# Moving the query/key splits and the LayerNorm normalisation of the third and fourth tile off VectorE, in a decoder layer

## The edit

For the third and fourth tile (index 2 and 3, `LATE = 2`), ScalarE copies a projection from PSUM to the low half of `stage` (a new step "qk out"), and GpSimd makes the split from there in four operations: it multiplies by 4096 with a negative sign, adds, subtracts and subtracts again. It uses the first half of the tile's slot of `xin` as scratch. Each of the first three operations is followed by a wait on its own semaphore. The PSUM bank of a projection is free after the copy. The normalisation "ln apply" of these two tiles goes to GpSimd as well. The tables that give out PSUM banks account the projection's bank to ScalarE with 550 instead of 1400 ns. Tiles 0 and 1 are unchanged.

```diff
+LATE = 2
...
-            steps += [("qk", j, k), ("split", j, k + 1), ("store", j, k + 1)]
+            steps += [("qk", j, k), ("qk out", j, k + 1), ("split", j, k + 1), ("store", j, k + 1)]
...
-            held[EMPTIED_BY[name][0], n, a] = b
+            held["qk out" if name == "qk" and n >= LATE else EMPTIED_BY[name][0], n, a] = b
...
-            engine = [g for s, g in EMPTIED_BY.values() if s == name][0]
+            engine = "act" if name == "qk out" else [g for s, g in EMPTIED_BY.values() if s == name][0]
...
         @block.gpsimd
...
+            def link(ins):
+                links[0] += 1
+                ins.then_inc(pool_own, 1)
+                pool.wait_ge(pool_own, links[0])
...
+                elif name == "ln apply" and n >= LATE:
+                    pool.wait_ge(rstd1, n + 1)
+                    for s in range(SUBS):
+                        pool.tensor_scalar(xin[:, n % 2, s, :], xin[:, n % 2, s, :], mv1[:, n % 2, s, 0:1],
+                                           rs1[:, n % 2, s:s + 1], ALU.subtract, ALU.mult).then_inc(n1, 1)
...
+                elif name == "split" and n >= LATE:
+                    i = 2 * CH * n + a
+                    high, low = stage[:, i % STAGE, 0, :], stage[:, i % STAGE, 1, :]
+                    both = xin[:, n % 2, 0:2, :].rearrange("p s d -> p (s d)")
+                    pool.wait_ge(qk_copied, 2 * CH * (n - LATE) + a + 1)
+                    link(pool.tensor_scalar(high, low, float(-HIGH_BITS), None, ALU.mult))
+                    link(pool.tensor_tensor(both, low, high, ALU.add))
+                    link(pool.tensor_tensor(high, both, high, ALU.subtract))
+                    pool.tensor_tensor(low, low, high, ALU.subtract).then_inc(qk_split, 1)
...
         @block.scalar
...
+                elif name == "qk out":
+                    i = 2 * CH * n + a
+                    act.wait_ge(qk_psum, i + 1)
+                    act.wait_ge(stored[i % STAGE], 16 * (i // STAGE))
+                    act.activation(stage[:, i % STAGE, 1, :], bank_of("qk", n, a), ACT.Copy).then_inc(qk_copied, 1)
...
         @block.vector
...
-                elif name == "ln apply":
+                elif name == "ln apply" and n < LATE:
...
-                elif name == "split":
+                elif name == "split" and n < LATE:
...
         @block.tensor
...
+                elif user == "qk" and i >= LATE:
+                    pe.wait_ge(qk_copied, 2 * CH * (i - LATE) + b + 1)
```

More of the change, by code:

```diff
@@ L284 @@
          "gT": 800, "down": 1400, "columns": 1600, "gates": 1000, "shift": 300, "scores": 400, "scan": 250}
-EMPTYING = {"modulate": 800, "split": 1400, "v out": 600, "y": 700, "yT out": 400, "x1": 1000, "hT out": 900,
+EMPTYING = {"modulate": 800, "qk out": 550, "split": 1400, "v out": 600, "y": 700, "yT out": 400, "x1": 1000, "hT out": 900,
             "route out": 300, "gated": 900, "gT out": 500, "out": 450}
@@ L489, in decoder_layer @@
         own = sem("own")
+        pool_own = sem("pool_own")
         sil_th = sem("sil_th")
@@ L504, in decoder_layer @@
         qk_psum = sem("qk_psum")
+        qk_copied = sem("qk_copied")
         qk_split = sem("qk_split")
@@ L673, in _ @@
         def _(pool):
+            links = [0]
+            def link(ins):
+                links[0] += 1
+                ins.then_inc(pool_own, 1)
+                pool.wait_ge(pool_own, links[0])
             pool.memset(stage[:, 0, 0, :], 0.0).then_inc(cold, 1)
```

## What the kernel has to compute

```python
h = layernorm(x) * (1 + ca) + sa
q, k, v = split(h @ W_qkv, 3)                 # 16 heads of 16
a = softmax(q @ k.T / 4 + alibi + causal)     # per head, 2048 x 2048
x = x + ga * ((a @ v) @ W_o)
h = layernorm(x) * (1 + cb) + sb
x = x + gb * ffn(h, G, gate_w, up_w, down_w, lora_A, lora_B)
```

## The kernel as it stood

| | |
|---|---|
| time, median of 3 runs | 652.07 us (648.71 to 656.3) |
| the profiled execution's own time | 653.26 us |
| its span in the profile | 651.5 us |
| TensorE busy (PE) | 589.4 us, 90% |
| VectorE busy (DVE) | 441.5 us, 68% |
| ScalarE busy (ACT) | 358.3 us, 55% |
| GpSimd busy (POOL) | 54.9 us, 8% |
| chain that ended last | PE 61%, DVE 13%, ACT 3%, issue 2%, POOL 2% |

### One profiled run, no edit

One profiled execution on the slowest core, in us unless ns is written; L12 is line 12 of the kernel. 1 busy time (PEld: TensorE's weight loads), 2 busy tenths in 40 slices (PEclk: granted clock), 3 DMA queues, 4 the chain that ended last, 5 costly groups with the idle time before them and its releaser, 6 DMA issues.

```text
span 651.5 us, 13967 instructions
## 1 busy us (share of the span) xinstructions
PE 589.4 (90%) x5424; PEld 288.8 (44%) x5424; DVE 441.5 (68%) x756; ACT 358.3 (55%) x754; POOL 54.9 (8%) x85
## 2 busy tenths in 40 slices
PE   7786859988999998799999999999999999998977
PEld 4444535444445444344444444344444444443454
DVE  2573736878685778987887888777678877831145
ACT  1102323345544654366677677677767676767732
POOL 1000000301010101001001001001001010101042
PEclk7886759998999999799999999999999999998999
DMA  6726735333262611010010010010010000000010
GB/s 192 161 87 88 225 86 158 123 88 90 65 185 40 116 32 36 1 44 2 10 36 3 10 36 2 2 43 3 3 44 2 18 1 19 2 13 7 9 34 32
DMA packets 22911, 34.99 MB, mean 54 GB/s; under 512 B 3800, under 2 KB 10840, under 8 KB 22712
## 3 DMA queue, kind: packets, MB, share of 16 engines
q1 hardware_dynamic: 20940, 31.73, 18.3%
q10 hardware_dynamic: 1908, 2.38, 2.1%
HBM read 23.34 MB, written 11.80 MB: 54 GB/s over the span
## 4 chain that ended last, share of the span: by engine, by line
PE 61%; DVE 13%; ACT 3%; issue 2%; POOL 2%; DVEq 0%; ACTq 0%
PE bank L1116 18%; PE bank L1096 12%; PE bank L1069 9%; DVE part_max L878 8%; PE bank L1176 4%; PE bank L1194 4%; PE bank L1091 3%; ACT probs L754 2%; PE bank L1150 2%; PE bank L1065 2%; PE bank L1132 1%; PE bank L1166 1%; PE bank L1187 1%; PE bank L1040 1%; PE bank L1030 1%
## 5 line engine op out<-in xcount | busy, mean ns | idle before, releaser
L754 ACT ACTIVATE probs<-bank 128x512 f32<-128x512 f32 (+1 forms) x576 | 297.5, 573 | 155.4 <-PE bank L1096 145.8
L878 DVE TENSOR_REDUCE part_max<-bank 128x2 f32<-128x1024 f32 (+3 forms) x302 | 315.8, 1069 | 93.6 <-PE bank L1069 91.8
L1116 PE MATMUL bank<-probs,vt 128*17 128x256 f32 (+1 forms) x2432 | 177.6, 370 | 2.5 <-ACT yT_sb L777 2.4
L1096 PE MATMUL bank<-qaug,kaug 54*128 54x512 f32 (+3 forms) x640 | 147.8, 463 | 2.5 <-DVE part_max L878 1.4
L1069 PE MATMUL bank<-kaug,qaug 52*128 52x512 f32 (+3 forms) x640 | 134.3, 424 | 15.4 <-DMA qaug<-qk_parts 6.7
L1096 PEld LDWEIGHTS bank<-qaug,kaug 54*128 54x128 f32 x640 | 62.9, 191 | 70.9 <-issue 41.0
L1069 PEld LDWEIGHTS bank<-kaug,qaug 52*128 52x128 f32 x640 | 65.6, 195 | 29.5 <-issue 11.6
L1116 PEld LDWEIGHTS bank<-probs,vt 128*17 128x17 f32 x2432 | 42.5, 96 | 74.7 <-issue 52.5
L1091 PE MATMUL bank<-halves_sb 64*128 64x128 bf16 x512 | 38.3, 229 | 12.9 <-DMA qaug<-shift_rows 7.0
L1065 PE MATMUL bank<-halves_sb 64*128 64x128 bf16 x512 | 38.8, 230 | 10.3 <-DVE part_max L878 7.0
L1091 PEld LDWEIGHTS bank<-halves_sb 64*128 64x128 bf16 x512 | 15.5, 97 | 51.8 <-issue 23.9
(11 more groups left out here) (124 smaller groups left out, 426.8 us busy)
## 6 DMA issues: line engine op xcount, KB each, us to landing
qk_parts<-stage SPq DMA_DIRECT2D x16, 512.0 KB, 3.3
kaug<-qk_parts SPq DMA_DIRECT2D x42, 128.0 KB, 4.0
qaug<-qk_parts SPq DMA_DIRECT2D x72, 64.0 KB
work_sb<-x SPq DMA_DIRECT2D x14, 128.0 KB, 2.2
out<-work_sb SPq DMA_DIRECT2D x14, 128.0 KB, 1.8
xin<-x SPq DMA_DIRECT2D x3, 512.0 KB, 4.2
vt<-wmod SPq DMA_DIRECT2D x2, 512.0 KB, 4.3
wqkv_sb<-wqkv SPq DMA_DIRECT2D x1, 768.0 KB, 7.7
```

Source lines behind the costliest of these rows:

```text
L754: act.activation(probs[:, at + par, 0:w], bank[:, BANK["scores", m + par, 0], 0:w], ACT.Exp, scale=SCALE).then_inc(exp_done, 1)
L878: ins = dve.tensor_reduce(part_max[:, n % 2, :, SUBS * pr + s, c], bank[:, first:first + 2, 0:w], AX.X, ALU.max)
L1096: ins = pe.matmul(bank[:, BANK[name, m + par, 0], col:col + w], kaug[rows, 2 * g + pr, TOK * kb:TOK * (kb + 1)], qaug[rows, 2 * g + pr, TO ...
L1116: ins = pe.matmul(bank[32 * hh:32 * hh + VC, ACC, query:query + w], vt[:, kb, GROUP * g + hh, :], probs[:, GROUP * (chunk % RING_CHUNKS) + ...
```

## Timing with the edit

Run time went up by 0.63%.

The changed kernel takes 658.50 us (median of 20 runs, 652.01 to 665.20); the kernel before 656.12 us (20 runs, 648.71 to 659.47). The ratio is 1.0063 with a 95% interval of 1.0037 to 1.0089, so the change costs about 4 us (2.4 to 5.8). The 652.07 us of the first three runs of the kernel before lay low among its twenty. The profiled execution of the changed kernel took 658.81 us, with a span of 657.0 us.

The account below looks back on a forecast made before the run. No single engine was taken as the bound from about 110 to 195 us: TensorE walks in order, held by VectorE. Gains of 4.1 and 1.5 us less 1.5 us of cost, about 4 us, gave 648.0 us, range 639.0 to 657.0.

Parts of the forecast that it names:

- TensorE's in-order walk, held by VectorE: From about 110 to 195 us, TensorE goes through its steps in order and waits for VectorE to empty PSUM banks.
- 4.1 us of VectorE's 14.3 us on the path: Eight splits and eight normalised blocks leave VectorE, 14.3 us; three splits on the chain, 4.1 us, are the likely gain.
- 1.5 us more for banks that are free sooner: Perhaps 1.5 us more gain, as TensorE gets the projection's bank sooner and scans are reduced earlier.
- the 5.6 us: The whole forecast gain: 4.1 us from work leaving VectorE and 1.5 us from earlier banks and scan reductions.
- the step that failed: Each tile's normalisation on GpSimd, and FFN hand-offs queued behind a split there, should cost about 1.5 us in all.
- 4.9 us forecast: Length of one tile's normalisation on GpSimd, at 1.23 us a block, where VectorE took 1.6 us.
- The ScalarE copies it priced at 573 ns: Eight added copies on a half idle ScalarE, each like an exponential of the same shape, 573 ns.
- The strongest way to a slower kernel: Beside the fourth tile's projections, TensorE waits for two FFN hand-offs behind whole GpSimd splits, 12 us: about 660 us.

## Afterwards

### Why the prediction was wrong

The prediction was 648 us, 4 us faster, with 639 to 657 us as the range; the kernel is about 4 us slower, at 658.5 us.

**Main cause.** Two costs came with the move to GpSimd, together 7.6 us, give or take 3 (a ratio of 1.0063 with both and of 0.9947 with neither), against a gain of 3.5 us. One is the normalisation of the fourth tile, which takes 4.85 us on GpSimd instead of 1.38 on VectorE, between the tile's statistics and TensorE's transposes; TensorE stood still for 2.9 us. The other is that GpSimd's operations on two tensors hold VectorE: five VectorE operations ended about 1 us late, four of them at the very end of a GpSimd operation and the fifth with its rest still to do after it, and TensorE waited for the row maxima behind them, for 1.1 and 1.4 us, and ran at 1.2 GHz for a while after each of these waits. With both costs taken away (normalisation back on VectorE, and GpSimd's split made of operations that read one tensor, which leaves the split itself out) the kernel took 649.63 us against 654.29 for the kernel before on that chip. With the normalisation alone put back the ratio was 1.0033, with the one-tensor operations alone 1.0050: either cost by itself eats the gain. The traces say the same of the 640 matmuls from 119 us on, beside the moved steps: they took 78.13 us before, 84.30 us after the change, 81.06 and 80.61 us with one of the two costs taken away, and 76.97 us with both.

**Waits and clock.** Of the 6.2 us by which these matmuls took longer, TensorE's idle time is 1.7 us (from 7.51 to 9.16). The other 4.5 us are the same matmuls running longer: TensorE's granted clock, in the mean, was 0.90 of 2.4 GHz in place of 0.98, and a projection, most of it at 1.2 GHz, took 3.13 us instead of 1.72. The prediction had no term for the clock.

**What bounds the stretch.** The prediction took TensorE's in-order walk, held by VectorE, as the bound from 110 to 195 us. That was right in the main: nearly all of the difference between the two traces arises between 119 and 197 us, and the waits that went (1.8 us) or shrank (2.4 to 1.7 us) were for row maxima on VectorE. It left out that a stretch held by waits can be lengthened by TensorE's clock as well.

**The gain.** It put 4.1 us of VectorE's 14.3 us on the path, and 1.5 us more for banks that are free sooner. The kernel with neither cost gained 3.5 us (1.2 to 5.8), and 1.2 us between 119 and 197 us in its one trace. So the 5.6 us are at the upper edge of what was measured, and probably too much: the wait of 2.4 us became one of 1.7, since the fourth tile's statistics, which stayed on VectorE, still stand ahead of the row maximum.

**The costs: the step that failed.** It put the normalisation and the FFN's hand-offs that queue on GpSimd at "about 1.5 us in all". In its place stood costs of 7.6 us, give or take 3, for two reasons.

- The normalisation was costed well in length (4.9 us forecast, 4.85 measured), but its price fits only the old schedule. There the transposes began 2.65 us after the normalisation was done, which would have hidden all but 0.8 of the 3.5 us extra; with the normalisation alone on GpSimd, and the splits where they were, the wait was indeed only 0.7 us. With the splits gone from VectorE, TensorE reached the transposes earlier relative to the statistics (3.3 us after them instead of 5.2) and waited for 2.9 us. The gain in front of a slower step turned into a wait at it. The price of this by the traces is 3.6 us.
- That a busy GpSimd lengthens VectorE's operations was not in the sum at all; by the traces it costs 4.1 us. It could be seen in the trace of before: there a VectorE operation on 16 numbers a partition took 0.66 us instead of 0.18, on VectorE's timeline

```profile
127.30 0.66 DVE L893 TENSOR_TENSOR shift<-neg_max,shift 128x16 f32<-128x16 f32 x1
```

beside the last of GpSimd's two-tensor operations on the weights (the second of these two ends at 127.92 us, the VectorE operation at 127.95):

```profile
126.51 1.41 POOL L695 TENSOR_TENSOR w_down_sb<-w_down_sb,yT_sb 128x256 f32<-128x256 f32 x2
```

The mean of such a group hides it, the longest of the group shows it.

The Trainium skill has this in "SBUF — State Buffer", section "Who interferes with whom": a VectorE instruction with two SBUF inputs contends with a GpSimd instruction that reads SBUF, as do copies and tensor-scalar operations in the modes that use both ports, and whichever is first holds the pair for the whole instruction. The traces agree where GpSimd reads two tensors (four of the five ends within 0.03 us of each other; which was first cannot be told for one of them, where the two began 0.02 us apart), and disagree where it reads one: there the VectorE operation took 0.37 us and ended 0.86 us ahead of GpSimd's.

The ScalarE copies it priced at 573 ns, as exponentials of the same shape. That is the mean over two shapes; one of 128x512 took 597 ns, and so did the copies. The sum does not hang on it.

**The strongest way to a slower kernel.** It named TensorE waiting for FFN hand-offs behind whole splits on GpSimd, 12 us. That did not happen: the waits for these hand-offs are the same in both traces (1.6 and 2.3 us in sum), and only with the longer one-tensor splits was there one more, of 0.5 us. The outcome, 658.5 us, is near the 660 us that it gave, but by another way: the nearness is luck.

**The range.** Its middle rested on 652.07 us, the median of three runs; over 20 runs the kernel before took 656.12 us, and single runs of one kernel lie over 10 us apart. This alone puts the same forecast 4 us too low, and with it the range, which the result missed by 1.5 us; that the kernel became slower and not faster is not owed to it.

**What stays open.** No run changed TensorE's clock by itself, and each kernel has one trace. The fall from 124.5 to 131.3 us, after a wait of 1.1 us, came again with the normalisation put back, and in none of the four kernels without GpSimd's two-tensor splits. The fall after the wait of 1.4 us did not come again with the normalisation put back, though the wait did. So the traces tie the lower clock to the waits, but they do not say how much of it another execution would show. The ScalarE copies and the new bank assignment were not tried apart either; with both costs gone they leave a faster kernel. The waits of the third tile's moved steps, ahead of 119 us, were not read apart: there the two traces end up level.

### What to carry to other kernels

Moving work to GpSimd is not free for VectorE: while GpSimd read two tensors here, some of VectorE's own operations on SBUF data waited for its end, so look for the longest of each group of small VectorE operations and for its neighbour on GpSimd. Move only what nobody waits for next: a step between statistics and the matmul that needs them cost most of its extra length here (2.9 of 3.5 us) once the engine ahead of it got faster. Price a slower step against the schedule that the change makes, not against the slack of the old one. And count TensorE's busy time and granted clock beside its waits: here the same matmuls running longer were 4.5 of 6.2 us.

### What the runs showed of the hardware

- GpSimd's two-tensor operations of 1.27 us held four small VectorE operations to their own end within 0.03 us: two with two inputs (1.03 and 1.20 us instead of 0.17) and two tensor-scalar ones (1.31 us instead of 0.23, 1.17 instead of 0.17). A fifth, with two inputs on 512 columns, ended 0.55 us after GpSimd's. Row maxima (1.21 to 1.23 us on 1024 columns, 1.22 in the mean) and other reads of PSUM beside them kept their length.
- GpSimd's one-tensor operations of 1.2 to 1.5 us held VectorE's two-input operations only until about 0.6 us after their start (three cases: 0.37, 0.41 and 0.48 us long instead of 0.17). A tensor-scalar one on 4 numbers was held for 0.1 us to the end of such an operation (0.27 us instead of 0.17), in the kernel before as in the changed one.
- On 512 columns GpSimd took 1.27 us for two tensors, and 1.49 for one with a constant; VectorE's split operation on as many took 0.69.
- The same 640 matmuls kept TensorE busy for 70.62 us at a mean granted clock of 0.98 and for 75.14 us at 0.90; a projection took 1.72 us at 2.4 GHz, and 3.13 us when most of it ran at 1.2 GHz.
